# The last mixture-of-experts feed-forward of an eight-stage network: one written-out stream of steps, two pairs of output banks, coefficients spread by transfers

## The diff under test

The hardware loop over the chunks becomes one written-out stream of 96 steps on every engine. Chunks use two pairs of output banks in turn (6, 7 and 4, 5). The coefficients are no longer split and multiplied out by a matmul: they are transposed in float32, written to an internal DRAM tensor with one row for each expert, and for each block two transfers read a row of 512 and repeat it over 96, 64 or 32 partitions into one of three buffers, which VectorE multiplies by. The end of a chunk (add, measure, reciprocal root, normalise) is cut into eleven pieces that VectorE does behind steps 1 to 11 of the next chunk, and the chunk is stored then; the fourth chunk's pieces follow at the end, and the last `boundary` is gone. The low part of the tokens gets its own buffer, and the second step after next waits for the product of gate and up (`gu_ready`) where it waited for the weighted product (`hw_ready`).

```diff
@@ -2341,8 +2335,9 @@
 
 
     E, I, TOP = 32, 96, 4
-    sel = w["sel"][0:96, :].bitcast(BF16)
+    c_rows = w["c_rows"]
     NH = E * I // P
+    FINISH = 11
     with ExitStack() as ctx:
         sb = lambda name, shape, dt=F32: ctx.enter_context(nc.sbuf_tensor("l3f_" + name, shape, dt))
         sem = lambda name: ctx.enter_context(nc.semaphore("l3f_" + name))
@@ -2353,31 +2348,34 @@
         left = sb("left", [P, NT, E + 8 - TOP])
         wsum = sb("wsum", [P, NT])
         cw = sb("cw", [P, NT, E])
-        rest = sb("rest", [P, NT, E])
-        c3 = sb("c3", [P, NT, 3, E], BF16)
-        c3T = sb("c3T", [3 * E, TOK], BF16)
+        cT = sb("cT", [P, NCH, P])
+        cbuf = sb("cbuf", [P, 3, CN])
         sg = sb("sg", [P, 2, CN])
         gu = sb("gu", [P, 2, CN])
         hw = sb("hw", [P, 2, CN])
 
         x_hi = sb("x_hi", [P, KD, TOK], F32R)
-        x_lo = xT[:, :, :].bitcast(F32R)
+        x_lo = sb("x_lo", [P, KD, TOK], F32R)
         w_hi = sb("w_hi", [P, 3, 3 * KD, P], F32R)
         w_lo = sb("w_lo", [P, 3, 3 * KD, P], F32R)
         h_hi = sb("h_hi", [P, 2, CN], F32R)
         h_lo = sb("h_lo", [P, 2, CN], F32R)
         lw = ln_scratch(sb, CH)
+        ve, rs, tmp = sb("ve", [P, CH]), sb("rs", [P, CH]), sb("tmp", [P, CH])
         bank = lambda i: psum[:, i, :]
-        GB, UB, CB = [bank(0), bank(1)], [bank(2), bank(3)], [bank(4), bank(5)]
-        Y = psum[:, 6:8, :].rearrange("p a (t n) -> p (a t) n", t=2)
+        GB, UB = [bank(0), bank(1)], [bank(2), bank(3)]
+        TB = bank(2).rearrange("p (j n) -> p j n", j=NCH)
+        Y = [psum[:, a:a + 2, :].rearrange("p a (t n) -> p (a t) n", t=2) for a in (6, 4)]
         LOGITS = bank(0).rearrange("p (t e) -> p t e", t=NT)
 
         logit_ps = sem("logit_ps")
         nm_ready = sem("nm_ready")
         ex_ready = sem("ex_ready")
-        c3_ready = sem("c3_ready")
-        c3T_ps = sem("c3T_ps")
-        c3T_ready = sem("c3T_ready")
+        c_ready = sem("c_ready")
+        cT_ps = sem("cT_ps")
+        cT_ready = sem("cT_ready")
+        c_stored = sem("c_stored")
...
@@ -2389,65 +2387,89 @@
         hlo_ready = sem("hlo_ready")
         used = sem("used")
         z_ready = sem("z_ready")
-        steps = sem("steps")
+        normal = sem("normal")
+        stored = sem("stored")
         route_steps = sem("route_steps")
 
         with nc.Block() as block:
+            @block.sync
+            def _(sp):
+                sp.wait_ge(cT_ready, 1)
+                for t in range(CH):
+                    sp.dma_start(c_rows.rearrange("e (j t n) -> t e j n", j=NCH, t=CH)[t], cT[t * E:(t + 1) * E, :, :]).then_inc(c_stored, 16)
+                sp.wait_ge(c_stored, 16 * CH)
+
+                def store(b):
+                    for i in range(2):
+                        tiles = slice(b * CH + 2 * i, b * CH + 2 * i + 2)
+                        sp.wait_ge(normal, 2 * b + i + 1)
+                        sp.dma_start(w["out_rows"][:, tiles, :], x_sb[:, tiles, :]).then_inc(stored, 16)
+
+                for n in range(NCH * NH):
+                    if n >= 3:
+                        sp.wait_ge(hw_ready, n - 2)
+                    if n > NH and n % NH == FINISH + 3:
+                        store(n // NH - 1)
+                    first = n % NH * P
+                    for x in range(first // I, (first + P - 1) // I + 1):
+                        lo, hi = max(x * I, first) - first, min((x + 1) * I, first + P) - first
+                        row = c_rows[x:x + 1, n // NH * CN:(n // NH + 1) * CN]
+                        sp.dma_start(cbuf[lo:hi, n % 3, :], row.broadcast_to((hi - lo, CN))).then_inc(c_loaded[n % 3], 16)
+                store(NCH - 1)
+                sp.wait_ge(stored, 16 * 2 * NCH)
+
             @block.tensor
             def _(pe):
                 mm = nc.tensor.matmul
-
-                def clear_output():
-
-                    for a in (6, 7):
-                        mm(bank(a), c["zero"], bc(c["idb"], 1, 4), start=True, stop=False)
 
                 w["early"](pe)
                 for t in range(NT):
                     for k in range(KD):
                         last = mm(LOGITS[:, t, :], xT[:, k, t * P:(t + 1) * P], w["router"][:, k, :], start=(k == 0), stop=(k == KD - 1))
                 last.then_inc(logit_ps, 1)
-                pe.wait_ge(c3_ready, 1)
-                for t in range(NT):
-                    last = nc.tensor.transpose(psum[0:3 * E, 2 + t // 8, (t % 8) * P // 2:(t % 8 + 1) * P // 2].bitcast(BF16),
-                                               c3[:, t, :, :].rearrange("p a e -> p (a e)"), c["idb"])
-                last.then_inc(c3T_ps, 1)
-                pe.wait_ge(c3T_ready, 1)
-                with pe.Fori(0, NCH) as b:
-                    pe.wait_ge(xlo_ready, b + X0 + 1)
-                    chunk = bass.ds(b * CN, CN)
-
-                    def hidden(e):
-                        pe.wait_ge(wlo_ready, b * NH + e + 1 + W0)
-                        if e >= 2:
-                            pe.wait_ge(hw_ready, b * NH + e - 1)
-                        for first, bk in ((0, GB), (KD, UB)):
-                            for k in range(KD):
-                                hi, lo = w_hi[:, e % 3, first + k, :], w_lo[:, e % 3, first + k, :]
-                                mm(bk[e % 2], hi, x_hi[:, k, chunk], start=(k == 0), stop=False)
-                                mm(bk[e % 2], hi, x_lo[:, k, chunk], start=False, stop=False)
-                                mm(bk[e % 2], lo, x_hi[:, k, chunk], start=False, stop=(k == KD - 1))
-                        mm(CB[e % 2], sel[:, e * P:(e + 1) * P], c3T[:, chunk], start=True, stop=True).then_inc(h_ps, 1)
-
-                    def down(e):
-                        pe.wait_ge(hlo_ready, b * NH + e + 1)
-                        if e == 0:
-                            pe.wait_ge(z_ready, b + 1)
-                            clear_output()
-                        both = lambda ap: ap.rearrange("p k n -> p (k n)")
-                        hi, lo = both(w_hi[:, e % 3, 2 * KD:, :]), both(w_lo[:, e % 3, 2 * KD:, :])
-                        for t in range(CH):
-                            tokens = slice(t * P, (t + 1) * P)
-                            mm(Y[:, t, :], h_hi[:, e % 2, tokens], hi, start=False, stop=False)
-                            mm(Y[:, t, :], h_hi[:, e % 2, tokens], lo, start=False, stop=False)
-                            last = mm(Y[:, t, :], h_lo[:, e % 2, tokens], hi, start=False, stop=(e == NH - 1 and t % 2 == 1))
-                        last.then_inc(used, 1)
-
-                    for e in range(NH + 1):
-                        if e < NH:
-                            hidden(e)
-                        if e >= 1:
-                            down(e - 1)
+                pe.wait_ge(c_ready, 1)
+                for j in range(NCH):
+                    last = nc.tensor.transpose(TB[:, j, :], cw[:, j * CH:(j + 1) * CH, :].rearrange("p t e -> p (t e)"), c["id"])
+                last.then_inc(cT_ps, 1)
+                pe.wait_ge(cT_ready, 1)
+
+                def hidden(n):
+                    chunk = slice(n // NH * CN, (n // NH + 1) * CN)
+                    pe.wait_ge(wlo_ready, n + 1 + W0)
+                    if n % NH == 0:
+                        pe.wait_ge(xlo_ready, n // NH + X0 + 1)
+                    if n >= 2:
+                        pe.wait_ge(gu_ready, n - 1)
+                    for first, bk in ((0, GB), (KD, UB)):
+                        for k in range(KD):
+                            hi, lo = w_hi[:, n % 3, first + k, :], w_lo[:, n % 3, first + k, :]
+                            mm(bk[n % 2], hi, x_hi[:, k, chunk], start=(k == 0), stop=False)
+                            mm(bk[n % 2], hi, x_lo[:, k, chunk], start=False, stop=False)
+                            last = mm(bk[n % 2], lo, x_hi[:, k, chunk], start=False, stop=(k == KD - 1))
+                    last.then_inc(h_ps, 1)
+
+                def down(n):
+                    b, e = n // NH, n % NH
+                    if e == 0:
+                        if b >= 2:
+                            pe.wait_ge(z_ready, 2 * (b - 1))
+                        for a in range(2):
+                            mm(Y[b % 2][:, 2 * a:2 * a + 2, :], c["zero"], bc(c["idb"], 1, 4), start=True, stop=False)
+                    pe.wait_ge(hlo_ready, n + 1)
+                    both = lambda ap: ap.rearrange("p k n -> p (k n)")
+                    hi, lo = both(w_hi[:, n % 3, 2 * KD:, :]), both(w_lo[:, n % 3, 2 * KD:, :])
+                    for t in range(CH):
+                        tokens = slice(t * P, (t + 1) * P)
+                        mm(Y[b % 2][:, t, :], h_hi[:, n % 2, tokens], hi, start=False, stop=False)
+                        mm(Y[b % 2][:, t, :], h_hi[:, n % 2, tokens], lo, start=False, stop=False)
+                        last = mm(Y[b % 2][:, t, :], h_lo[:, n % 2, tokens], hi, start=False, stop=(e == NH - 1 and t % 2 == 1))
```

(135 more changed lines are left out.)

## What the kernel has to compute

```python
def _L3_ffn_ref(hidden_states, gate, gate_up_proj, down_proj):   # 32 experts, top 4, hidden 256, inter 96
    x = hidden_states.reshape(-1, HIDDEN)
    routing_weights = jax.nn.softmax(jnp.einsum('TD,DE->TE', x, gate), axis=-1)
    top_k_weights, top_k_indices = jax.lax.top_k(routing_weights, TOP_K)
    top_k_weights = top_k_weights / top_k_weights.sum(axis=-1, keepdims=True)
    ...
    router_weights = router_weights.at[token_indices, top_k_indices].set(top_k_weights)
    gate_up = jnp.einsum('TD,EDF->TEF', x, gate_up_proj)
    g, u = jnp.split(gate_up, 2, axis=-1)
    gated = u * jax.nn.silu(g)
    next_states = jnp.einsum('TEF,EFD->TED', gated, down_proj)
    next_states = (next_states * router_weights[..., None]).sum(axis=1)
...
x = _layernorm(x + _L3_ffn_ref(x, L3_ffn_gate, L3_ffn_gate_up_proj, L3_ffn_down_proj), axis=-1)
return x
```

## Where the time went without the edit

| | before |
|---|---|
| median of 3 runs | 2869.26 us |
| profiled execution, its own time | 2871.77 us |
| its span | 2870.0 us |
| PE (TensorE) busy | 2458.3 us, 86% |
| DVE (VectorE) busy | 1950.0 us, 68% |
| ACT (ScalarE) busy | 1388.7 us, 48% |
| the loop over the four chunks, 2407 to 2853 us: PE busy | 432.8 of 446 us |
| the same: DVE busy | 334.9 of 446 us |
| granted TensorE clock in it | 0.99 |
| mean DMA traffic over the span | 22 GB/s |

### Its profile

One profiled execution on the slowest core, in us unless ns is written; L12 is line 12 of the kernel. 1 busy time (PEld: TensorE's weight loads), 2 busy tenths in 40 slices (PEclk: granted clock), 3 DMA queues, 4 the chain that ended last, 5 costly groups with the idle time before them and its releaser, 6 DMA issues. The chain is left out here.

```text
span 2870.0 us, 42744 instructions
## 1 busy us (share of the span) xinstructions
PE 2458.3 (86%) x14000; PEld 1902.9 (66%) x14000; DVE 1950.0 (68%) x4407; ACT 1388.7 (48%) x3745; POOL 483.5 (17%) x406
## 2 busy tenths in 40 slices
PE   7997999979999999998798879777777667999997
PEld 5665666657777777777576668645554436877876
DVE  3665588865665657556555778767787866777777
ACT  4664577754454445444222133276776753333332
POOL 2442200020000000000121000065665650000000
PEclk9998999989999999999899989888888877999998
DMA  4001000001100011003000000100000003000000
GB/s 156 11 11 60 1 1 0 0 34 34 33 29 10 27 33 33 18 15 106 26 0 0 0 1 1 50 5 5 8 4 4 4 1 144 1 0 0 0 0 29
DMA packets 28090, 63.87 MB, mean 22 GB/s; under 512 B 4208, under 2 KB 16496, under 8 KB 26480
## 3 DMA queue, kind: packets, MB, share of 16 engines
q1 hardware_dynamic: 28016, 62.93, 6.1%
HBM read 54.27 MB, written 2.10 MB: 20 GB/s over the span
## 5 line engine op out<-in xcount | busy, mean ns | idle before, releaser
L2098 ACT ACTIVATE l3a_pr<-psum,l3a_nm 128x128 f32<-128x128 f32 (+1 forms) x512 | 207.1, 430 | 110.8 <-DVE l3a_nm L2206 110.8
L2474 ACT ACTIVATE l3f_sg<-psum 128x512 f32<-128x512 f32 x96 | 57.5, 599 | 235.5 <-PE psum L2430 235.5
L1105 ACT ACTIVATE l1a_pr<-psum,l1a_nb,l1a_rq 128x128 f32<-128x128 f32 (+1 forms) x256 | 127.2, 509 | 78.7 <-DVE l1a_nb L1191 73.1
L2206 DVE TENSOR_REDUCE l3a_nm<-psum 128x2 f32<-128x256 f32 (+1 forms) x256 | 124.8, 550 | 50.4 <-PE psum L1930 50.0
L2427 PE MATMUL psum<-l3f_x_hi,l3f_w_hi 128*128 x384 | 152.8, 398 | 7.1 <-DVE l3f_w_lo L2513 7.1
L113 DVE TENSOR_TENSOR x_sb<-psum,x_sb 128x512 f32 (+3 forms) x48 | 41.6, 866 | 172.1 <-PE psum L1044 104.9
L2429 PE MATMUL psum<-l3f_x_hi,l3f_w_lo 128*128 x384 | 152.6, 397 | 0.0
L2428 PE MATMUL psum<-xT,l3f_w_hi 128*128 x384 | 151.2, 394 | 0.0
L1367 POOL TENSOR_TENSOR l1f_acc<-l1f_t 128x512 f32<-128x512 f32 x4 | 6.3, 1572 | 838.7 <-DVE l1f_t L1433 838.7
L2441 PE MATMUL psum<-l3f_w_hi,l3f_h_hi 128*128 128x256 f32 x384 | 127.4, 332 | 7.9 <-DVE l3f_h_lo L2533 7.9
L2061 POOL TENSOR_TENSOR l3a_pr<-l3a_pr,l3a_ratio 128x256 f32<-128x256 f32 (+1 forms) x128 | 103.5, 830 | 171.5 <-DVE l3a_ratio L2215 171.5
(11 more groups left out here) (455 smaller groups left out, 7441.5 us busy)
## 6 DMA issues: line engine op xcount, KB each, us to landing
l1a_kT<-l1a_o_dram SPq DMA_DIRECT2D x64, 256.0 KB, 2.7
w_l3f_all<-l3f_all_dram SPq DMA_DIRECT2D x1, 9216.0 KB, 25.6
w_l0f_w<-l0f_w_dram SPq DMA_DIRECT2D x2, 2048.0 KB, 9.9
w_l1f_all<-l1f_all_dram SPq DMA_DIRECT2D x1, 2560.0 KB, 8.7
cf_sb<-xT SPq DMA_DIRECT2D x9, 256.0 KB, 2.5
x_sb<-x_dram SPq DMA_DIRECT2D x1, 2048.0 KB, 8.6
l0a_xc<-xT SPq DMA_DIRECT2D x8, 256.0 KB, 2.5
w_l1a_q<-l1a_q_dram SPq DMA_DIRECT2D x1, 2048.0 KB, 8.2
```

Source lines behind the costliest of these rows:

```text
L1105: last = nc.scalar.activation(pr[:, n % 2, i, s], S[n % 2][:, i, s], ACT.Exp, bias=nb[:, n % 2, t, i:i + 1], scale=rq[:, t, 2 * n + i:2 * ...
L2098: last = nc.scalar.activation(pr[:, r, a, g, k], S[:, g, k], ACT.Exp, bias=nm[:, i % 2, g, t:t + 1], accum_out=sums[:, r, a, g, t:t + 1])
L2206: last = nc.vector.tensor_reduce(nm[:, i % 2, 2 * pair:2 * pair + 2, t], S[:, 2 * pair:2 * pair + 2, t * P:t * P + (t + 1) * P], AX.X, ALU ...
```

## A guess before measuring

The prediction took TensorE to set the pace. Savings of 22.5 us (coefficient matmul), 15 (chunk ends), 2 (front) and 4 (end) sum to 43.5, so 2869 - 43 = 2826 us, between 2818 and 2842.

## Timing with the edit

Run time went down by 1.7%.

The changed kernel takes 2820.5 us (median of 4 runs, 2818.55 to 2821.34) against 2869.26 us; the ratio is 0.9825, 95% interval [0.9808, 0.9842]. It is 48.8 us faster, 5 us more than the 43 forecast, and inside the range of 2818 to 2842.

The account below looks back on a forecast made before the run.

Parts of the forecast that it names:

- The coefficient matmul costs 0.24 us a step, 22.5 in all: In each of 96 steps on TensorE: removing the 512-column coefficient matmul, at 0.24 us between starts, saves about 22.5 us.
- A step should take 4.2 us: Inside a chunk: without the coefficient matmul, a step goes from 4.44 us to 4.2 us.
- The three chunk ends cost 16 us, and 15 of them are won: At the three chunk boundaries: each costs about 5.4 us, 16 in all, of which 15 are counted as saved.
- The eleven pieces fill VectorE's idle time and may give back 1 or 2 us: On VectorE: eleven chunk-end pieces of 0.3 to 0.9 us just fill its idle time, perhaps giving back 1 or 2 us.
- In front 3 us, less 1 for the round trip through DRAM: Before the first chunk: dropped split passes and a smaller PSUM copy save 3 us; coefficients' DRAM trip delays 1 to 2.
- The end shrinks by 4 us: Behind the last chunk: from its add to the normalisation's end, 11.5 us becomes about 7.5, 4 less.
- The risk named, that repeating a DRAM row over partitions is slow: Coefficient transfers: 15 us a block would make a step 5 us and the time about 2903 us; slower had chance 0.04.

## Afterwards

### Why the prediction was right, and what it mis-sized

The main cause of the 48.8 us: TensorE sets the pace of this stage, and the change took from it one matmul in each of 96 steps and every wait at a chunk end. With one 512-column matmul put back into each step, adding zero, the changed kernel took 2842.85 us and not 2820.5: the matmul is 22.3 us, 0.232 each. The chunk ends of the kernel before cost 16.6 us (from the last `down` of one chunk to that of the next 111.41, 112.49 and 112.39 us, less 24 steps of 4.44); the changed kernel still spends 0.45 on each, to clear a pair of output banks, so 15.3 are won. A further 3 us came with the steps and is not explained: a step went from 4.44 to 4.18 us, and was 4.41 with the matmul put back. The rest is a shorter front and a shorter end.

- **"The coefficient matmul costs 0.24 us a step, 22.5 in all": right.** 22.3 us by the run with the matmul put back. The distance between the starts of neighbouring matmuls gave it; the modelled length of one, 0.39 us, would have given 37. The Trainium skill ("TensorE: Matmul & The Clock Gate", section "Back-to-back issue gap") gives N / 2.4 + 2.5 ns as the gap of an isolated matmul at full clock, which is an estimate of 0.216 us for 512 columns, and about 131 ns for each in a stream of weight loads and matmuls. The measured 0.232 is 7% above the first and far from the second, although this is such a stream, and the measurement decides.
- **"A step should take 4.2 us": it did, 4.18, but the sum left some of it out.** From 4.44 to 4.18 is 0.26 a step, 25 us in all, and the sum had only the 22.5 of the matmul. The twelve other matmuls of a `hidden` took 2.78 us in the kernel before and 2.75 in the changed one. This is the largest part of what the sum missed inside the chunks, and its cause is open.
- **"The three chunk ends cost 16 us, and 15 of them are won": right.** They were 16.6 us, and 15.3 are won. With the add and the measuring done at once behind each chunk, the changed kernel took 2839.76 us (TensorE waits 4.25 us at each end for the low weights and then runs 7 to 12 matmuls at half clock). With TensorE's old order alone it took 2834.32 us (TensorE idles 1.90 us between the last two `down`s of each chunk, the drain, and has a lower clock behind two of the three). With both it took 2831.64 us, with a drain of 1.9 and a hold of 1.5 us at its ends at full clock, where the old kernel had 2.0 and 1.9. So the end of a chunk is a drain and a hold by VectorE, which overlap in part, and a fall of the clock that comes in some ends and not in others. The hardware loop's own turn is at most 0.5 us, by ends at full clock compared.
- **"The eleven pieces fill VectorE's idle time and may give back 1 or 2 us": they cost nothing.** In the changed kernel TensorE was busy 101.00 of 101 us in each of the three windows with the pieces. Two of the pieces (two statistics of 0.42 us) are longer than VectorE's idle 0.71 us, but `down` needs the low part of h only some half a microsecond after it is ready, and the lag is made up in the next steps. The 1.3 us that stay at the ends are TensorE's clearing of the banks, which the prediction did not count; that the 15 came out so close is in part luck.
- **"In front 3 us, less 1 for the round trip through DRAM": low by about 1.** The first `hidden` came 4.3 us earlier within the stage. The stores of the coefficients landed after 3.0 us, the first row after 2.8, and the first product waited 1.39 us, so TensorE waited 1.52 us at the first `down` where it had waited 0.47. The net is 3.3 us. The Trainium skill ("DMA: Bandwidth & Descriptors", section "Anatomy of one DMA — SWDGE (gpsimd) path") gives a fixed cost of about 2 us for each DMA issued on the gpsimd path; these transfers were issued by SyncE, and two in a row took 5.8 us here.
- **"The end shrinks by 4 us": 5.4.** From the last add to the end of the normalisation it was 6.8 us and not the 7.5 forecast (11.5 before), because the copy of the measurements and the start of a new block are gone too, and the last store ended 2.8 us after it where that was 3.4.
- **The risk named, that repeating a DRAM row over partitions is slow, did not come.** 256 KB a step landed in 2.5 to 2.9 us a transfer in the median, 4.2 at most, with 12.5 us to spare for them; all 96 products but the first found their coefficients there.
- Another 0.9 us lie ahead of the stage, in code that did not change.

What stays open: why the twelve other matmuls of a `hidden` together take 0.03 us less in the changed kernel; and which part of the 13.8 us of the old order alone is the order. Its profile shows 10.7 us in the stage, and the rest lies ahead of it, where profiles differ by up to 6 us. A stream with a single pair of output banks was not tried: the add comes in pieces behind steps 1 and 2, and the `down` ahead of step 2 would wait for it.

### What to carry to other kernels

Where TensorE is full, price a matmul by the distance between starts and multiply; a pass of selection or spreading over all the units cost 0.23 us of each 4.44 us step here, and transfers that repeat a row can carry it while their queue is idle. At the end of an outer loop look for two waits that belong together, the drain (nothing between the last two dependent steps) and the hold (the slower engine finishes before it feeds the next steps): put back alone, the hold cost 20.0 us of this stage and the drain 10.7, and both together 12.9, as they overlap. Here a second pair of accumulators and an add in pieces let both go at once. The pair without the pieces is the 20.0 us; the pieces without the pair were not tried. Compare stretches of the changed stage, not spans, when the effect sought is below the spread of the stages ahead.

### What the runs showed of the hardware

- The same idle time did not always cost clock. After a wait of 1.9 to 2.0 us TensorE went on at 2.4 GHz in some chunk ends (granted clock 1.00) and fell to 1.2 GHz for a stretch in others (0.57 over 4 us); after 4.25 us it fell at all three ends (0.50 at the third). A fall in the old kernel cost about 1 us an end: the last `down`, for which VectorE waits, ran 0.21 us a matmul and not 0.12, and the rest of the slow stretch hid in the following wait for VectorE.
- A row of 2 KB in DRAM read for up to 96 partitions landed as fast as other transfers of its size here: 192 KB in 2.8 us in the median, beside 256 KB of ordinary weights in 2.7.
- Four times the code in a written-out stream of 96 steps showed no wait for instructions on TensorE in the middle windows.
